# Layer 1's attention scores as eight 32-row products a tile, in three groups of PSUM banks

## What was changed

`KBD` keeps, for every 32 rows, only the keys of the two heads that live in them: its last-but-one axis has length 2 in place of 8, and the mask `pairm` is the sum of every second column of `headm`. The scores of a tile are eight products of 32 rows by 308 columns, one for each block `c` and group of rows `r`, in place of two times three products of 128 rows by 462, 462 and 308 columns. They go in three groups, `SCORES`: three, three and two products, each into a bank of its own; within a group all rows differ. `s_done` counts groups, `l_ready` counts products. VectorE's `logits` are eight operations of 308 columns. On TensorE the third group stands between `product(i, 1)` and `turn_out(i - 1)`; on VectorE the order is group 0, copy, `turned_x`, group 1, the maxima of block 0, group 2, `turned`.

```diff
--- before.py
+++ after.py
@@ -115,6 +115,7 @@
         cnti = sb("cnti", [P, E], I32)
         cntf = sb("cntf", [P, 3, E])
         negm = sb("negm", [P, 2, HC * 2])
+        pairm = sb("pairm", [P, 2])
 
         xs = tiles[:, 0:2 * D].rearrange("p (u n) -> p u n", u=2)
         ybuf = tiles[:, 2 * D:4 * D].rearrange("p (u n) -> p u n", u=2)
@@ -151,7 +152,8 @@
         LG1 = W[:, 7 * WSIZE[1] + 1024:7 * WSIZE[1] + 1152]
 
         w_end = WSLOTS[1] * WSIZE[1]
-        KBD = W[:, w_end:w_end + 4928].rearrange("p (c b h s) -> p c b h s", c=DK, b=B, h=HC)
+
+        KBD = W[:, w_end:w_end + 4 * 2 * S2].rearrange("p (c b h s) -> p c b h s", c=DK, b=B, h=2)
         PR = W[:, w_end + 4928:w_end + 9856].rearrange("p (u h s) -> p u h s", u=2, h=HEADS)
         PT = W[:, w_end + 9856:w_end + 11904].rearrange("p (g n) -> p g n", g=4)
         PL = arena[:, 2560:2560 + 2 * HEADS * KR].rearrange("p (u h s) -> p u h s", u=2, h=HEADS)
@@ -279,6 +281,15 @@
         def shared_tile(l, i):
 
             return i if i < NS[l] else i - SLOT_TILES
+
+
+        SCORES = [[(0, 0), (0, 1), (0, 2)], [(0, 3), (1, 0), (1, 1)], [(1, 2), (1, 3)]]
+
+        def bank_left(i, g, k):
+
+            if g:
+                return 8 * i + 3 * (g - 1) + k + 1
+            return 8 * (i - 1) + (6 + k if k < 2 else 5) + 1
 
         NB = [2, 2, 2, 4]
         XU = [[sum((SLOT_TILES + NB[m] - 1 - u) // NB[m] for m in range(l) if u < NB[m]) for u in range(4)] for l in range(LAYERS)]
@@ -468,7 +479,7 @@
                     def mask(i):
                         u = i % 2
                         wait(pool, side_in[u], 32 * (i // 2 + 1))
-                        wait(pool, l_ready, 6 * (i - 1))
+                        wait(pool, l_ready, 8 * (i - 1))
                         pool.tensor_scalar(neg[:, u, :], msk[:, u, :], 1.0, NEG, ALU.subtract,
                                            ALU.mult).then_inc(neg_ready, 1)
 
@@ -727,15 +738,15 @@
                                               xT[:, i % 2, k, :], start=(k == 0), stop=(k == DK - 1))
                         m.then_inc(q_done, 1)
 
-                    def scores(i, c):
-                        if c == 0:
+                    def scores(i, g):
+                        if g == 0:
                             wait(pe, q_ready, i + 1)
-                        for g in range(3):
-                            n = min(3, HC - 3 * g)
-                            wait(pe, l_ready, 6 * i + 3 * c + g - 2)
-                            pe.matmul(ps[2 + g][:, 0:n * S2], qT[:, i % 2, c, :],
-                                      KBD[:, c, i // NTB, 3 * g:3 * g + n, :].rearrange("p h s -> p (h s)"),
-                                      start=True, stop=True).then_inc(s_done, 1)
+                        for k, (c, r) in enumerate(SCORES[g]):
+                            wait(pe, l_ready, bank_left(i, g, k))
+                            m = pe.matmul(ps[2 + k][:, 0:2 * S2], qT[32 * r:32 * (r + 1), i % 2, c, :],
+                                          KBD[32 * r:32 * (r + 1), c, i // NTB, :, :].rearrange("p h s -> p (h s)"),
+                                          start=True, stop=True)
+                        m.then_inc(s_done, 1)
 
                     def copied(i, g):
                         return (pt_a, 2 * i + g // 2) if g % 2 else (pt_v, 3 * i + g // 2)
@@ -811,6 +822,7 @@
                     scores(0, 0)
                     queries(1)
                     scores(0, 1)
+                    scores(0, 2)
                     for i in range(NT):
                         if i + 1 < NT:
                             scores(i + 1, 0)
@@ -827,6 +839,8 @@
                             queries(i + 2)
                         product(i, 0)
                         product(i, 1)
+                        if i + 1 < NT:
+                            scores(i + 1, 2)
                         if i:
                             wait(pe, xT_ready, C0[1] + min(i + 3, NT))
                             wait(pe, xg_ready, C0[1] + i - 2 if i > 2 else 0)
@@ -1150,7 +1164,7 @@
                     def queries(i):
                         u = i % 2
                         wait(act, q_done, i + 1)
-                        wait(act, s_done, 6 * (i - 1))
+                        wait(act, s_done, 3 * (i - 1))
                         for c in range(DK):
                             m = act.activation(qT[:, u, c, :], ps[1][:, c * P:(c + 1) * P], ACT.Identity,
                                                bias=bqk[:, 0, c:c + 1])
@@ -1352,12 +1366,13 @@
                         for b in range(B):
                             v.tensor_copy(ctxR[:, k, b, :].rearrange("p (j s) -> p j s", j=4),
                                           ctxT[:, k, b, P:S2].unsqueeze(1).to_broadcast([P, 4, KR])).then_inc(last_keys, 1)
+                    then(v.tensor_reduce(pairm[:, :], headm[:, :].rearrange("p (r h) -> p h r", h=2), AX.X, ALU.add))
                     v.wait_ge(set_act, 2)
                     for c in range(DK):
                         for b in range(B):
                             v.tensor_tensor(KBD[:, c, b, :, :],
-                                            kT[:, c, b * S2:(b + 1) * S2].unsqueeze(1).to_broadcast([P, HC, S2]),
-                                            headm[:, :].unsqueeze(2).to_broadcast([P, HC, S2]), ALU.mult).then_inc(set_v, 1)
+                                            kT[:, c, b * S2:(b + 1) * S2].unsqueeze(1).to_broadcast([P, 2, S2]),
+                                            pairm[:, :].unsqueeze(2).to_broadcast([P, 2, S2]), ALU.mult).then_inc(set_v, 1)
                     v.wait_ge(set_pe, 4)
 
                     v.wait_ge(added, 16 * SLOT_TILES)
@@ -1385,22 +1400,22 @@
                         wait(v, q_done, i - 1)
                         v.tensor_copy(xT[:, i % 2, :, :].rearrange("p k n -> p (k n)"), ps[5][:, 0:D]).then_inc(xT_ready, 1)
 
-                    def logits(i, c):
+                    def logits(i, g):
                         u = i % 2
-                        if c == 0:
+                        if g == 0:
                             wait(v, neg_ready, i + 1)
                             wait(v, pt_done, 5 * (i - 1))
-                        for g in range(3):
-                            n = min(3, HC - 3 * g)
-                            wait(v, s_done, 6 * i + 3 * c + g + 1)
+                        wait(v, s_done, 3 * i + g + 1)
+                        for k, (c, r) in enumerate(SCORES[g]):
+                            h = c * HC + 2 * r
                             v.scalar_tensor_tensor(
-                                PR[:, u, c * HC + 3 * g:c * HC + 3 * g + n, :],
-                                ps[2 + g][:, 0:n * S2].rearrange("p (h s) -> p h s", h=n), 0.25,
-                                neg[:, u, :].unsqueeze(1).to_broadcast([P, n, S2]), ALU.mult, ALU.add).then_inc(l_ready, 1)
+                                PR[:, u, h:h + 2, :],
+                                ps[2 + k][:, 0:2 * S2].rearrange("p (h s) -> p h s", h=2), 0.25,
+                                neg[:, u, :].unsqueeze(1).to_broadcast([P, 2, S2]), ALU.mult, ALU.add).then_inc(l_ready, 1)
 
                     def maxima(i, c):
                         u = i % 2
-                        wait(v, l_ready, 6 * i + 3 * c + 3)
+                        wait(v, l_ready, 8 * i + 4 * c + 4)
                         v.tensor_reduce(negm[:, u, c * HC:(c + 1) * HC], PR[:, u, c * HC:(c + 1) * HC, :], AX.X,
                                         ALU.max, negate=True).then_inc(mx1, 1)
 
@@ -1434,9 +1449,11 @@
                     late_rows(E0[1] - 1)
                     v.wait_ge(y_ready, E0[1])
                     turned_x(1)
-                    for c in range(DK):
-                        logits(0, c)
-                        maxima(0, c)
+                    logits(0, 0)
+                    logits(0, 1)
+                    maxima(0, 0)
+                    logits(0, 2)
+                    maxima(0, 1)
                     for i in range(NT):
                         u = i % 2
                         if i + 2 < NT:
@@ -1449,8 +1466,9 @@
                         if i + 2 < NT:
                             turned_x(i + 2)
                         if i + 1 < NT:
+                            logits(i + 1, 1)
                             maxima(i + 1, 0)
-                            logits(i + 1, 1)
+                            logits(i + 1, 2)
                         if i:
                             turned(i - 1)
                         copy(i, 2)
```

## The program it belongs to

```python
q = _split_heads(query @ wq_k + wq_b, H)          # H = 16, dh = 16
k = _split_heads(key_in @ wk_k + wk_b, H)         # 154 keys
v = _split_heads(value @ wv_k + wv_b, H)
logits = jnp.einsum('bhqd,bhkd->bhqk', q, k) / jnp.sqrt(jnp.asarray(dh, q.dtype))
neg = (1.0 - mask.astype(q.dtype)) * -1000000000.0
logits = logits + neg[:, None, :, :]
attn = jax.nn.softmax(logits, axis=-1)
attn = attn * group_prob[:, None, :, :]
out = jnp.einsum('bhqk,bhkd->bhqd', attn, v)
out = out.transpose(0, 2, 1, 3).reshape(query.shape[0], -1, H * dh)
return out @ wo_k + wo_b
```

## The kernel as it stood

| | us |
|---|---|
| median of 3 runs (lowest to highest) | 1843.33 (1838.05 to 1849.37) |
| the profiled execution, its own time | 1836.31 |
| its span | 1834.4 |
| TensorE matmuls busy in the span | 1698.5 (93%) |
| VectorE busy | 856.7 (47%) |
| GpSimd busy | 653.9 (36%) |
| ScalarE busy | 479.1 (26%) |
| layer 1's score products (L736), 477.3 to 707.1 us of the span | 74.4 busy |

### One profiled run, no edit

One profiled execution on the slowest core, in us unless ns is written; L12 is line 12 of the kernel. 1 busy time (PEld: TensorE's weight loads), 2 busy tenths in 40 slices (PEclk: granted clock), 3 DMA queues, 4 the chain that ended last, 5 costly groups with the idle time before them and its releaser, 6 DMA issues.

```text
span 1834.4 us, 31737 instructions
## 1 busy us (share of the span) xinstructions
PE 1698.5 (93%) x11266; PEld 1543.1 (84%) x11266; DVE 856.7 (47%) x1858; ACT 479.1 (26%) x1536; POOL 653.9 (36%) x650
## 2 busy tenths in 40 slices
PE   7999999999899998599996799999999999998994
PEld 5898999999677777499996688898999998898993
DVE  4343222222587886545553543443333334574443
ACT  2421111111455554011110221322223222322321
POOL 3101333333376665134453211003333332305662
PEclk9999999999998999599998898999999999899997
DMA  8052222222710000222233600242222227203446
GB/s 314 24 221 62 36 39 38 35 39 39 285 30 25 29 29 27 78 41 47 47 53 90 267 12 18 93 161 58 36 36 41 36 33 272 88 27 67 70 72 164
DMA packets 74085, 145.62 MB, mean 79 GB/s; under 512 B 9659, under 2 KB 62191, under 8 KB 69071
## 3 DMA queue, kind: packets, MB, share of 16 engines
q0 software_dynamic: 32144, 45.93, 14.5%
q1 hardware_dynamic: 41791, 97.67, 14.1%
HBM read 101.76 MB, written 41.81 MB: 78 GB/s over the span
## 4 chain that ended last, share of the span: by engine, by line
PE 85%; DVE 7%; DMA 3%; issue 2%; ACT 2%; POOL 1%; SPq 0%; DVEq 0%; POOLq 0%; ACTq 0%
PE ps L612 34%; PE ps L626 29%; PE ps L765 3%; PE ps L736 3%; PE ps L1037 2%; PE ps L1028 2%; PE ps L751 2%; PE ps L579 1%; PE ps L594 1%; DVE W L1411 1%; PE ps L801 1%; DVE xn L1380 1%; PE ps L930 1%; PE ps L933 1%; PE ps L726 1%
## 5 line engine op out<-in xcount | busy, mean ns | idle before, releaser
L626 PE MATMUL ps<-W,misc 128*128 (+1 forms) x2200 | 505.0, 381 | 5.2 <-ACT misc L1101 3.5
L626 PEld LDWEIGHTS ps<-W,misc 128*128 128x128 f32 x2200 | 406.8, 191 | 56.2 <-ACT misc L1101 5.1
L549 POOL DMA_INDIRECT y_rows<-tiles,idx x127 | 208.5, 1642 | 471.3 <-DVE tiles L1769 464.2
L612 PEld LDWEIGHTS ps<-xT,X 128*128 128x128 f32 x2496 | 292.1, 193 | 11.8 <-issue 8.0
L1101 ACT ACTIVATE misc<-ps,b1T 128x128 f32<-128x128 f32 x660 | 182.5, 379 | 453.9 <-PE ps L612 453.9
L612 PE MATMUL ps<-xT,X 128*128 128x128 f32 x2496 | 293.1, 276 | 6.8 <-issue 6.8
L535 POOL DMA_INDIRECT tiles<-xn_rows,idx x137 | 139.3, 1017 | 273.2 <-DVEq L1736 194.8
L612 PEld LDWEIGHTS ps<-xT,W 128*128 128x128 f32 x1872 | 223.9, 194 | 8.3 <-issue 4.5
L612 PE MATMUL ps<-xT,W 128*128 128x128 f32 x1872 | 224.8, 277 | 3.4 <-issue 3.3
L1746 DVE COPY X<-W 128x2048 f32 x78 | 103.3, 1324 | 227.8 <-PE ps L612 227.8
L612 PE MATMUL ps<-arena,W 128*128 128x128 f32 x1280 | 157.3, 282 | 1.4 <-issue 1.4
(11 more groups left out here) (277 smaller groups left out, 1967.3 us busy)
## 6 DMA issues: line engine op xcount, KB each, us to landing
W<-in_w SPq DMA_DIRECT2D x18, 2048.0 KB, 17.4
W<-in_w SPq DMA_DIRECT2D x8, 1536.0 KB, 18.9
W<-in_w SPq DMA_DIRECT2D x9, 1024.0 KB, 17.7
y_rows<-X SPq DMA_DIRECT2D x64, 128.0 KB, 1.9
X<-y_rows SPq DMA_DIRECT2D x16, 512.0 KB, 7.1
xn_rows<-W SPq DMA_DIRECT2D x24, 256.0 KB, 2.1
tiles<-xn_rows,idx POOLq DMA_INDIRECT x137, 2.8
y_rows<-zb POOLq DMA_DIRECT2D x1, 2176.0 KB, 11.2
```

What stands on the lines that cost most here:

```text
L549: pool.indirect_dma_start(y_rows[0:ROWS_ALL, :], bass.IndirectOffsetOnAxis(ap=idx[:, j:j + 1].bitcast(U32), axis=0), ysl[u], None, compute ...
L612: m = pe.matmul(ps[2 * u + c // 4][:, c % 4 * P:(c % 4 + 1) * P], w1[l][j % 2][:, at:at + P] if is_slot(l, i) else W[:, E * WSIZE[l] + at: ...
L626: m = pe.matmul(ps[4 + 2 * bank_set(l, i)][:, 0:D], hT[l][:, i % 2, c * P:(c + 1) * P], W[:, bass.ds(e * WSIZE[l] + (DK * UP[l] + c * D), D)],
```

## Timing with the edit

The kernel now needs 1.6% more time.

| | before | after |
|---|---|---|
| median of 4 runs each (us) | 1846.35 | 1874.28 |
| lowest to highest | 1838.05 to 1857.22 | 1873.18 to 1885.81 |
| span of the profiled execution | 1834.4 | 1872.6 |
| mean granted clock over the span | 0.955 | 0.928 |

The kernel became slower: the ratio is 1.0162, with a 95% interval of 1.0094 to 1.0230. The time lies outside the predicted range. The median before is that of the three runs given earlier and a fourth. The medians differ by 27.9 us. The difference of the two profiled spans is larger, 38.2 us, because the profiled execution of the kernel before was a quick one (1836.31 us, under all four timed ones); the stage of the change holds all of it: from the first `product` of the stage to the last (the instruction with `zb`, once a tile) it is 494.37 to 716.98 us before and 495.56 to 756.11 us after, 222.6 and 260.6 us.

What follows compares the result with a forecast made beforehand. The prediction took layer 1's attention as bound by VectorE and TensorE handing one tile back and forth, 15.40 us a tile. 1843.3 - 8 (chain) - 11 (collision) = 1824 us, range 1808 to 1848.

Steps and rivals of the forecast that it cites:

- The gain on the chain: Layer 1's attention: scores on the chain fall from 2.07 to about 1.04 us; 0.5 us a tile paid out, some 8 us.
- The collision: Layer 1's normalisation starts just before GpSimd's weighting, 0.40 us for 1.85, in about 8 of 11 tiles: 11 us.
- The 32-row products overlap: TensorE's score groups: neighbouring products, on different array rows and in different banks, were costed as overlapping.
- The size: TensorE's score products: if they overlap, a group costs one 308-column product, 0.52 us.
- the way to the slower side that the prediction named: TensorE's 32-row products don't overlap: last group 1.03 us, tiles lose about 0.3 us, array shape changes added; about 1850 us.
- the 0.3 us a tile that was forecast: VectorE's logits: eight operations of about 0.46 us replace 0.63, 0.63 and 0.46 twice, 3.7 us for 3.4 us.

## Afterwards

### Why the prediction was wrong

**What was predicted.** 1824 us, a gain of about 19 us: TensorE's score work would shrink by overlap, 0.5 us a tile of that would be paid out, and VectorE's normalisation would slip in front of GpSimd's weighting in most tiles. The kernel took 1874.28 us against 1846.35, slower by 1.6%.

**The main cause is TensorE's granted clock.** In the stage of the change it went from 0.97 to 0.78, so that the half clock (1.2 GHz) held for about 115 us of the stage in place of 13, and the stage from 222.6 to 260.6 us. A loop of transposes that took 0.87 us at full clock took 1.71. In the one tile of the new kernel that ran at full clock throughout, with a normalisation of 0.40 us, it took 13.94 us; its like before took 13.99. The prediction costed the shorter score products as either a gain or worth nothing, where they are off the chain, and gave the clock no term at all. That is the step that failed: work that is off the chain kept TensorE busy, and taking it away made the work behind it slower.

**The gain on the chain failed too.** The prediction let the 2.07 us of scores on the chain become 1.04, the third group included, of which 0.5 us a tile would be paid out. The group in the middle did become shorter, about 1.0 us at full clock. But the third group brought more than its own 0.74 us. VectorE waits 1.0 us for it, and its logits then stand in front of the copy for which the values' product waits: 1.87 us from the group's start to that copy, where it was 0.74 before. So about 1 us was won and 1.1 us lost. Of the 1.58 us by which a regular tile grew (15.40 to 16.98), the chain puts some 1.3 us on the same transposes and queries run at half clock, and the scores between them lose some 0.3 us to it. Without this the tile would take about 15.4 us again, an estimate from these pieces.

**Where the low clock comes from, as far as it is shown.** Four forms of the new kernel, in two pairs, give the mean clock of the stage and the time at half clock, worked out from it. All four have the new order of groups, and each number is of one trace.

| | wait left | wait filled by extra products |
|---|---|---|
| 32-row products | 0.78, about 115 us | 0.82, about 94 us |
| 128-row products | 0.91, about 45 us | 0.95, about 25 us |

The kernel before has 0.97 and about 13 us.
- The form of the products goes with about 70 us of half clock, with the wait filled or not. TensorE was busy for 97% of the stage in the one filled kernel and for 95% in the other. Whether it is the rows or the shorter streaming in the overlapped form wasn't separated. The spells of 10 us and more at half clock are what they have more of: three and eight in the stage with the 32-row products, two and two with the 128-row ones, one in the kernel before. They make tiles of 18 to 23 us. In time the form isn't clear of noise: with 128-row products the new kernel is 1.0% slower than the one before (0.6 to 1.4), with 32-row products 1.6% (0.9 to 2.3), and with the wait filled both are 1.4% slower. Shorter products give back part of what the clock takes.
- The longer wait goes with about 20 us. In the kernel after, a group of score products takes 0.79 us where the old block took 2.24, and TensorE then waits 2.1 us for the normalised tile where it waited 0.8 us; the clock falls to 0.50 for some 3 us behind that wait, and a tile takes 16.98 us in place of 15.40. When the kernel before was run with its off-chain score block cut from 1232 columns to 462, with the old order and 128-row products, it took 0.6% more time (interval 0.2 to 1.0%) for less work: waits of 2.04 to 2.08 us, and some 3 us at half clock behind six of ten of them. So a longer wait often brings the fall, but not always. The Trainium skill, "TensorE: Matmul & The Clock Gate", section "HAM oscillation — how this bites in real kernels", describes a TensorE that is throttled again each time a wait for a DMA recurs. The new kernel's trace shows that pattern for a wait for VectorE (clock 1.00 before it, 0.50 behind it, seven times of seven), the shortened kernel's in six of ten tiles only.
- The order of the groups. With 128-row products, as many columns as before, it alone took the stage from 222.6 to 247.3 us, of the 38 that the change cost. A tile at full clock took 16.1 us in place of 15.40, an estimate of about 10 us over 15 tiles; the rest goes with the clock of 0.91. Moved one step earlier, the third group saved 0.3 us in the one tile that can be compared, but the clock fell to 0.71 and the kernel took 1896.64 us.

**The collision.** The prediction took 11 us for VectorE's normalisation starting in front of GpSimd's weighting, where it takes 0.40 us, and not behind it, where it takes 1.85. In the new kernel's regular tiles it still starts 0.47 us behind it (580.58 against 580.11 us) and takes 1.86 us. Seven of the fourteen normalisations take about 1.85 us, nine before. Of the seven that escaped, four stand at the start of the stage, as before, and three behind tiles in which the half clock had been long (mean clock 0.50 to 0.81). The times of both engines moved together, as the weighting hangs on the same chain of maxima and exponentials: a gap of some tenths between two engines that follow one another was no ground for a gain. And escaping is not enough. With the normalisation written as an operation on two tensors, the kernel before took 1841.48 us, the same as without (ratio 0.9982, 0.9958 to 1.0005). In its trace nine normalisations took 0.47 or 0.48 us, but in five of these tiles another operation of VectorE, an addition, took 1.89 to 2.29 us behind GpSimd's weighting in place of 0.42.

**What held.** The 32-row products overlap: three of them take 0.79 us where three of the same width over 128 rows took 1.72. The Trainium skill, "TensorEngine Tiling (Array Packing)", section "Key Properties", says that tiles work independently and that different ones can execute in parallel, and the trace agrees: two products of a group take 0.79 us as three do. The size was off: the prediction took 0.52 us for a group. So the way to the slower side that the prediction named, products that don't overlap, isn't what happened. VectorE's work rose by 2.5 us in the stage, about half of the 0.3 us a tile that was forecast.

**What stays open.** Why the 32-row products go with the lower clock at an equal busy share. Why the same wait was followed by half clock in six tiles and not in four. The kernels with the filled wait still had a shorter wait of 0.5 to 0.8 us for VectorE's copy in most tiles, so none of the runs shows the new order without recurring idle time. What a kernel free of the collision would take over the whole stage: two tiles without it at full clock took 13.8 and 14.0 us in the kernel before, but no run kept it away throughout. And why the earlier place of the third group made the clock worse.

### What to carry to other kernels

Before TensorE's work is made shorter, look at what it will do in the time set free: where it must wait for another engine anyway, the work is free, and without it the engine may come back at half clock, which makes the products on the chain dearer. The form of the work counts too, so measure the clock with the old form in the new order before the new form is blamed or praised. Read the granted clock of the stage beside the busy share: here 97% busy went with a clock of 0.82. And a group of scores that is moved must be placed by when its reader is ready, and by what stands behind that reader.

### What the runs showed of the hardware that was not expected

- In the kernel after, a wait of about 2.1 us of TensorE, once in a tile of 17 us, was followed by some 3 us at half clock each of the seven times that it came at full clock. In the kernel before with a shortened score block it was so six times of ten. The waits of 0.8 us in the 15.4 us tiles of the kernel before were not followed so.
- At nearly equal busy share (95 and 97%; one trace each) the stage with overlapped 32-row products had a mean granted clock of 0.82, that with 128-row products 0.95.
- VectorE's `scalar_tensor_tensor` on two tensors in SBUF of 128x256 took 0.47 us alone and 1.99 us when it started 0.47 us behind a 2.18 us `tensor_tensor` of GpSimd; `tensor_scalar` took 0.40 and 1.86 us. A `tensor_tensor` of the same size took 0.42 us alone and 2.29 us when it started 0.17 us behind that operation of GpSimd.
